# One row for the convolution's quantization, an embedding scaled before its maximum, a shorter routing chain, and new call orders in a token tower on eight cores

**Profile.** The page is one execution under the profiler, slowest core; times in us unless marked ns, Lnnn a source line. Parts: engine busy times, 40 slices in busy tenths (PEclk is TensorE's granted clock), DMA queues, the critical chain, the costliest instruction groups (busy, mean ns, idle before and its releaser), DMA issues.

```text
span 85.1 us, 1757 instructions; the slowest of 8 cores (84.2 to 85.1 us)
## 1 busy us (share of the span) xinstructions
PE 74.2 (87%) x498; PEld 46.5 (55%) x498; DVE 69.9 (82%) x320; ACT 57.4 (67%) x138; POOL 45.8 (54%) x107
## 2 busy tenths in 40 slices
PE   4978989999999999999999999999998998893300
PEld 3545959945458956795358596982642442330000
DVE  4279998997872687899997899999999996999950
ACT  2438444979989949996966799018899979690000
POOL 5087038505006606159410320985889998998970
PEclk9999999999999999999999999999999999999996
DMA  0307810000000000000000000000001100003033
GB/s 19 48 9 201 255 37 12 0 0 0 0 0 0 0 0 4 12 0 0 0 0 0 12 0 0 0 0 0 0 0 67 56 0 12 0 0 123 0 138 109
DMA packets 3469, 2.37 MB, mean 28 GB/s; under 512 B 482, under 2 KB 3072, under 8 KB 3460
## 3 DMA queue, kind: packets, MB, share of 16 engines
q1 hardware_dynamic: 3450, 2.25, 9.0%
q10 hardware_dynamic: 10, 0.01, 0.1%
HBM read 1.21 MB, written 1.05 MB: 27 GB/s over the span
## 4 chain that ended last, share of the span: by engine, by line
PE 50%; DVE 25%; POOL 10%; issue 4%; DMA 3%; ACT 2%; POOLq 1%; ACTq 1%; DVEq 0%
PE ps_o L561 13%; DVE acc L1276 10%; PE ps_s L544 6%; PE ps_y L628 5%; PE ps_s L522 4%; POOL half_sums L1650 4%; POOL out_sb L1666 3%; DMA y<-in_x_dram 3%; PE ps_o L491 2%; PE ps_a L506 2%; PE ps_o L470 2%; PE ps_y L460 2%; PE ps_a L531 2%; DVE acc L1265 2%; PE ps_y L378 2%
## 5 line engine op out<-in xcount | busy, mean ns | idle before, releaser
L561 PE MATMUL ps_o<-u,probs 128*128 128x129 f32 x128 | 15.5, 277 | 0.0
L561 PEld LDWEIGHTS ps_o<-u,probs 128*128 128x128 f32 x128 | 15.0, 192 | 0.9 <-ACT probs L843 0.6
L1276 DVE SCALAR_TENSOR_TENSOR acc<-ps_y,combine_y,acc 128x128 f32<-128x128 f32 x40 | 13.8, 345 | 1.1 <-PE ps_y L628 0.5
L870 ACT ACTIVATE y_odd<-ps_y,combine_y 128x128 f32<-128x128 f32 x40 | 11.4, 370 | 4.6 <-PE ps_y L628 4.5
L1650 POOL TENSOR_TENSOR half_sums<-y_odd 128x512 f32<-128x512 f32 (+1 forms) x9 | 10.3, 1147 | 4.0 <-ACT y_odd L870 4.0
L628 PE MATMUL ps_y<-expert_hi,h2T_hi 128*128 128x512 f16 x20 | 7.6, 380 | 1.9 <-DVE acc L1276 1.3
L1276 DVE SCALAR_TENSOR_TENSOR acc<-ps_s,combine_y,acc 128x128 f32<-128x128 f32 x24 | 8.3, 347 | 0.3
L843 ACT ACTIVATE probs<-th 128x1024 f32<-128x1024 f32 x8 | 8.4, 1054 | 0.2
L833 ACT ACTIVATE th<-ps_s,unscale 128x512 f32<-128x512 f32 x12 | 7.7, 682 | 0.6 <-PE ps_s L544 0.6
L628 PE MATMUL ps_y<-expert_hi,h2T_lo 128*128 128x512 f16 x20 | 7.6, 379 | 0.0
L628 PE MATMUL ps_y<-expert_lo,h2T_hi 128*128 128x512 f16 x20 | 7.6, 379 | 0.0
(11 more groups left out here) (264 smaller groups left out, 185.4 us busy)
## 6 DMA issues: line engine op xcount, KB each, us to landing
out_dram<-out_sb SPq DMA_DIRECT2D x3, 256.0 KB, 2.0
expert_w<-in_L_ffn_expert_w_dram SPq DMA_DIRECT2D x1, 512.0 KB, 5.8
beta_w<-in_L_ffn_beta_w_dram SPq DMA_DIRECT2D x1, 512.0 KB, 6.8
out_dram<-out_sb SPq DMA_DIRECT2D x2, 128.0 KB, 1.8
attn_w<-n_attention_weights_dram SPq DMA_DIRECT2D x1, 64.0 KB, 2.7
emb<-in_L_tok_emb_weight_dram SPq DMA_DIRECT2D x1, 56.0 KB
conv<-n_L_tok_conv_weight_dram ACTq DMA_DIRECT2D x1, 1.0 KB
emb<-in_L_tok_emb_weight_dram SPq DMA_DIRECT2D x1, 6.5 KB
```

The source lines that it names most:

```text
L561: last = nc.tensor.matmul(o, probs[b % 2][:, t, s * P:(s + 1) * P], u1[b][:, t, 0:D + 1], start=(t == 0), stop=(t == J - 1))
L870: last = nc.scalar.activation(y_odd[i // 2 % 4][:, i % 2, n, :], y, ACT.Copy, scale=combine_y[b][:, j, HE + n:HE + n + 1])
L1276: nc.vector.scalar_tensor_tensor(acc[b][:, j, :], y_slot(b, j)[0][0][:, e * D:(e + 1) * D], combine_y[b][:, j, e:e + 1], acc[b][:, j, :], ...
```

**Timings so far.**

| | before |
|---|---|
| time, median of 2 runs | 87.75 us (87.57 to 87.93) |
| time of the profiled execution | 86.82 us |
| its span, slowest core (the other seven) | 85.1 us (84.2 to 84.3) |
| busy: TensorE, VectorE, ScalarE, GpSimd | 74.2, 69.9, 57.4, 45.8 us |

**Computes.**

```python
# x: (32, 512) int32 tokens; vocabulary 125, D = 128, E = 8, TOP_K = 2
def fake_quant(w):
    scale = jnp.max(jnp.abs(w)) / 127.0
    wq = jnp.round(w / scale) * scale
    return w + jax.lax.stop_gradient(wq - w)

e = fake_quant(emb_weight)[jnp.clip(y, 0)]                  # (32, 512, 128)
x = jnp.pad(e, ((0, 0), (1, 0), (0, 0)))
h = relu(depthwise_conv(x, fake_quant(conv_weight)))        # two taps

u = layernorm(h)
scores = jnp.tanh((u @ attention_weights) @ u.T)            # (512, 512) for each sequence
h = h + softmax(scores) @ u

xf = layernorm(h)
logits = xf @ gate_w + mean(ins @ rmod_w)
rw, sel = top_k(softmax(logits), 2)
combine = sum(one_hot(sel, 8) * rw[..., None])
gam, bet = mean(ins @ gamma_w.T), einsum('nh,ehd->ed', ins, beta_w) / 16
mod = gam * (xf @ expert_w[e] + expert_b[e]) + bet[e]        # for every expert e
h = h + einsum('ne,end->nd', combine, mod)
```

**Change tried.** Four things are changed. (1) The convolution's taps are no longer turned into a column by TensorE, measured there, and spread again by a single-precision transpose: they are measured and quantized as one row of 256 numbers on one partition, by VectorE and one ScalarE operation, and half-precision products spread them. (2) The embedding is multiplied by 127/128 before its maximum is known, so the reciprocal is taken of the maximum itself, and the step is made separately. (3) Tokens arrive as 16 rows of 128 instead of 4 rows of 512. (4) Routing has 13 operations instead of 14: the second copy of the difference to the maximum, in the accumulation memory, is gone and the first one, in the main memory, is read. Its semaphores are one for each sequence, and so the routing of sequences 2 and 3 can stand interleaved. The order of calls is new on all four engines; the start, the part with sequences 2 and 3, and the end are shown.

```diff
-    H1_STEPS = 2 * QMAX * QMAX
+    EMB_UNIT = 128.0
+    H1_STEPS = 2 * QMAX * QMAX / EMB_UNIT
...
-        y = sb("y", [B, S], i32)
-        y_row = sb("y_row", [P, S], fp16)
+        y = sb("y", [B * J, P], i32)
...
+        route = [sem(f"route{b}") for b in range(B)]
         gexp_done = sem("gexp_done")
...
-        ROUTE = 14
+        ROUTE = 13
...
                     pe.wait_ge(onehot_ready[b - 2], 1)
-                nc.tensor.matmul(ps_y[b % 2][0:V, :], ident16[:, b:b + 1].to_broadcast([P, V]), y_row[:, :],
-                                 start=True, stop=True).then_inc(rows_mm, 1)
-
-            def turn_conv():
-
+                for q in range(J):
+                    row = b * J + q
+                    last = nc.tensor.matmul(ps_y[b % 2][0:V, q * P:(q + 1) * P],
+                                            ident16[:, row:row + 1].to_broadcast([P, V]), y_row[:, :],
+                                            start=True, stop=True)
+                last.then_inc(rows_mm, 1)
+
+            def spread_conv_step():
                 pe.wait_ge(one_made, 1)
-                pe.wait_ge(loaded["conv"], 16)
-                for k in range(2):
-                    last = nc.tensor.transpose(ps_o[0][:, k:k + 1], conv[:, k:2 * D:2], one[:, :])
-                last.then_inc(conv_mm, 1)
-
-            def spread_conv_max():
+                pe.wait_ge(conv_stepped, 1)
+                nc.tensor.transpose(ps_s[0][:, P:P + 1], conv_step[:, :].to_broadcast([1, P]), one[:, :])\
+                  .then_inc(conv_step_mm, 1)
+
+            def spread_taps():
+                pe.wait_ge(ident16_made, 1)
+                pe.wait_ge(taps_split, 1)
+                for part in range(2):
+                    last = nc.tensor.matmul(ps_s[1][0:V, 2 * part * D:2 * (part + 1) * D],
+                                            ident16[:, 0:1].to_broadcast([P, V]), taps[:, part, :, :],
+                                            start=True, stop=True)
+                last.then_inc(taps_mm, 1)
+
+            def spread_emb_max():
                 pe.wait_ge(ident_made, 1)
-                pe.wait_ge(conv_max_found, 1)
-                nc.tensor.transpose(ps_s[0][:, 0:P], conv_max[:, :].to_broadcast([P, P]), ident[:, :])\
-                  .then_inc(conv_max_mm, 1)
-
-            def spread_emb_max():
                 pe.wait_ge(emb_max_found, 1)
-                nc.tensor.transpose(ps_o[1][:, 0:V], emb_max[0:V, :].to_broadcast([V, P]), ident[0:V, 0:V])\
+                nc.tensor.transpose(ps_s[0][:, 0:V], emb_max[0:V, :].to_broadcast([V, P]), ident[0:V, 0:V])\
                   .then_inc(emb_max_mm, 1)
 
-            def spread_taps():
-                pe.wait_ge(taps_split, 1)
-                for part, columns in enumerate((taps_hi, taps_lo)):
-                    for k in range(2):
-                        at = (2 * part + k) * D
-                        last = nc.tensor.matmul(ps_s[1][0:V, at:at + D], columns[:, k:k + 1].to_broadcast([P, V]),
-                                                ident16[:, :], start=True, stop=True)
-                last.then_inc(taps_mm, 1)
-
             def spread_attn_max():
 
...
             experts(3, 0, 1)
+            turn_combine(3)
             experts(2, 2, 0)
             experts(3, 1, 1)
+            bias_rows(3)
             experts(2, 3, 0)
-            turn_combine(3)
+            experts(3, 0, 0)
             experts(3, 2, 1)
-            bias_rows(3)
             experts(3, 3, 1)
-            experts(3, 0, 0)
             experts(3, 1, 0)
             experts(3, 2, 0)
             experts(3, 3, 0)
...
             act.dma_start(conv[:, :], conv_weight.rearrange("d o k -> o (d k)")).then_inc(loaded["conv"], 16)
-            act.dma_start(y[:, :], tokens).then_inc(y_loaded, 16)
+            act.dma_start(y[:, :], tokens.rearrange("b (q t) -> (b q) t", q=J)).then_inc(y_loaded, 16)
 
 
             act.wait_ge(warm_made, 1)
             nc.scalar.activation(tables_in[:, :], warm[:, 0:1], ACT.Tanh)
+            def round_taps():
+                act.wait_ge(round_made, 1)
+                act.wait_ge(conv_stepped, 2)
+                nc.scalar.activation(taps_round[:, :, :], conv[:, :].rearrange("o (d k) -> o k d", k=2), ACT.Identity,
+                                     bias=rounder[:, :], scale=conv_inv[:, :]).then_inc(taps_rounded, 1)
+
             def one_hot_on_scalar(b):
 
                 act.wait_ge(tokens_made, 1)
...
 
+            round_taps()
...
+
+            def conv_steps():
+                dve.wait_ge(loaded["conv"], 16)
+                link(nc.vector.tensor_reduce(conv_top[:, :], conv[:, :], AX.X, ALU.max, apply_absolute_value=True))
+                nc.vector.tensor_scalar(conv_step[:, :], conv_top[:, :], 1.0 / QMAX, None, ALU.mult)\
+                  .then_inc(conv_stepped, 1)
+                dve.wait_ge(conv_stepped, 1)
+                nc.vector.reciprocal(conv_inv[:, :], conv_step[:, :]).then_inc(conv_stepped, 1)
+
+            def split_taps():
+                by_tap = conv[:, :].rearrange("o (d k) -> o k d", k=2)
+                dve.wait_ge(conv_stepped, 2)
+                link(nc.vector.tensor_scalar(taps_coarse[:, :, :], by_tap, conv_inv[:, :], COARSE * ROUND,
+                                             ALU.mult, ALU.add))
+                dve.wait_ge(taps_cleared, 1)
+                link(nc.vector.tensor_scalar(taps[0:1, 0, :, :], taps_coarse[:, :, :], COARSE * ROUND, None,
+                                             ALU.subtract))
+                dve.wait_ge(taps_rounded, 1)
+                nc.vector.scalar_tensor_tensor(taps[0:1, 1, :, :], taps_round[:, :, :], ROUND, taps[0:1, 0, :, :],
+                                               ALU.subtract, ALU.subtract).then_inc(taps_split, 1)
+
+            def quant_emb():
+                dve.wait_ge(emb_lifted_done, 1)
+                dve.wait_ge(emb_max_mm, 1)
...
+                link(nc.vector.tensor_reduce(quant_top[:, :], ps_s[0][:, 0:V], AX.X, ALU.max))
+                link(nc.vector.reciprocal(quant_inv[:, :], quant_top[:, :]))
+
+            def quantize_emb():
+                link(nc.vector.tensor_scalar(emb_q[0:V, :], emb_lifted[0:V, :], quant_inv[0:V, 0:1],
+                                             ROUND / EMB_UNIT,
...
+                                             ALU.mult, ALU.add))
+
+            def make_h_scale():
+                link(nc.vector.tensor_scalar(quant_step[:, :], quant_top[:, :], EMB_UNIT / QMAX, None, ALU.mult))
+                dve.wait_ge(conv_step_mm, 1)
+                nc.vector.tensor_tensor(h_scale[:, :], ps_s[0][:, P:P + 1], quant_step[:, :], ALU.mult)\
+                  .then_inc(h_scaled, 1)
 
             def measure_emb():
...
                   .then_inc(emb_max_found, 1)
-
-            def measure_conv():
-                dve.wait_ge(conv_mm, 1)
-                nc.vector.tensor_reduce(conv_max[:, :], ps_o[0][:, 0:2], AX.X, ALU.max, apply_absolute_value=True)\
-                  .then_inc(conv_max_found, 1)
-
-            def quant_conv():
-                dve.wait_ge(conv_max_mm, 1)
-                link(nc.vector.tensor_reduce(quant_top[:, 1:2], ps_s[0][:, 0:P], AX.X, ALU.max))
-                link(nc.vector.tensor_scalar(quant_step[:, 1:2], quant_top[:, 1:2], 1.0 / QMAX, None, ALU.mult))
-                link(nc.vector.reciprocal(quant_inv[:, 1:2], quant_step[:, 1:2]))
-
-            def quant_emb():
-                dve.wait_ge(emb_max_mm, 1)
-                link(nc.vector.tensor_reduce(quant_top[:, 0:1], ps_o[1][:, 0:V], AX.X, ALU.max))
-                link(nc.vector.tensor_scalar(quant_step[:, 0:1], quant_top[:, 0:1], 1.0 / QMAX, None, ALU.mult))
-                link(nc.vector.reciprocal(quant_inv[:, 0:1], quant_step[:, 0:1]))
-
-            def split_taps():
-                nc.vector.tensor_scalar(taps_coarse[:, :], ps_o[0][:, 0:2], quant_inv[:, 1:2], COARSE * ROUND,
-                                        ALU.mult, ALU.add)
-                link(nc.vector.tensor_scalar(taps_round[:, :], ps_o[0][:, 0:2], quant_inv[:, 1:2], ROUND,
-                                             ALU.mult, ALU.add))
-                link(nc.vector.tensor_scalar(taps_hi[:, :], taps_coarse[:, :], COARSE * ROUND, None, ALU.subtract))
-                nc.vector.scalar_tensor_tensor(taps_lo[:, :], taps_round[:, :], ROUND, taps_hi[:, :],
-                                               ALU.subtract, ALU.subtract).then_inc(taps_split, 1)
-
-            def quantize_emb():
-                link(nc.vector.tensor_scalar(emb_q[0:V, :], emb[0:V, :], quant_inv[0:V, 0:1], ROUND,
-                                             ALU.mult, ALU.add))
-
-            def make_h_scale():
-                nc.vector.tensor_tensor(h_scale[:, :], quant_step[:, 0:1], quant_step[:, 1:2], ALU.mult)\
-                  .then_inc(h_scaled, 1)
+                nc.vector.tensor_scalar(emb_lifted[0:V, :], emb[0:V, :], QMAX / EMB_UNIT, None, ALU.mult)\
```

(209 more changed lines are left out.)

182 lines of the change are left out of this document (72 added, 110 removed).

**After the run.** The edit cost 3.1% of the run time.

| | before | changed |
|---|---|---|
| time, median | 87.39 us (86.80 to 87.93, 10 runs) | 90.08 us (89.67 to 90.40, 11 runs) |
| ratio, 95% interval | | 1.031 (1.027 to 1.035): slower |
| span of the slowest core in the profiled execution | 85.1 us | 88.1 us |
| spans of its eight cores | seven at 84.2 to 84.3, one at 85.1 us | three at 84.2 to 84.5, five at 87.5 to 88.1 us |

A forecast was written before the change was run, and what follows sets the result against it. Bounds in turn: the embedding table at the start, then a full TensorE, near the end a full VectorE too. Gains 0.3 + 0.1 + 0.3 + 0.3 + 0.4 = 1.4 us take 87.75 to 86.3 us, range 84.9 to 87.7.

The forecast's parts named there:

- The start was to gain 0.3 us: Start: shorter token conversion and one link fewer, less three small operations ahead of the quantized embedding; net 0.3 us earlier.
- Its largest term: Start: the tokens' conversion of 0.60 us on four partitions now handles a quarter of the elements on each; 0.3 us.
- The link that was to save 0.1 us: Start: one link fewer behind the embedding's maximum on the way to the table; 0.1 us.
- Routing and orders were to gain 0.7 us: Reordering the middle 0.1 us, one routing operation gone four times 0.3 us, interleaved routing of sequences 2 and 3 0.3 us.
- the end 0.4 us: End: the last odd half goes ahead of GpSimd's three output sums, so it no longer waits for them; 0.4 us.
- VectorE's own last additions then set the end: End: with the odd half first, VectorE's last additions, not GpSimd, would finish the kernel; the ground for 0.4 us.
- The named way to the other side: Sequence 3's routing delays sequence 1's additions, banks free later, TensorE stalls; cost 1.9 us, giving 88.2 us.

**Why the time went up, and why the prediction was wrong.**

**The main cause.** The changed kernel took 90.08 us against 87.39 (ratio 1.031, 1.027 to 1.035), because TensorE ran at its low level, 1.2 GHz, until 12 to 14 us on most of the cores whose tokens landed late (GpSimd started on them at 4.0 us or later there, and at 3.1 or 3.2 us on the early cores). Its products with the embedding table start 106 ns apart there and 56 ns apart on the early cores; from the first of them to the first transpose behind them the slowest core took 7.97 us, an early one 5.53. With five more products of TensorE between the convolution's step and the tokens, whose result nobody reads, no core was over 87 us any more (46 of 96 were), and the kernel took 87.76 us, 1.004 of before. The kernel before had late tokens as well, on one core of the profiled execution, but they cost it 0.9 us there; they now cost 3.9 us. Over all executions on record the slowest core ended at 85.0 to 86.3 us before and ends at 87.6 to 88.4 us now.

**Why the new start loses the level.** On a late core it leaves TensorE idle twice: 1.00 us ahead of the tokens (0.59 us on the late core before) and 0.76 us ahead of the table (0.23 us before). Either one alone did not keep the level down. With the first filled and the second left, the kernel took 87.76 us. With the second filled and the first left, the level rose by about 9 us on all five late cores, on two of them before the filling began, and it took 88.34 us. The old start with four warming products (products whose result nobody reads) removed had 1.12 us of idle time ahead of the tokens but 0.23 ahead of the table on one late core; its level was up at 8.47 us there, on none of the eight traced cores later than about 10 us, and it took 87.83. Both gaps together do not always cost the level either: of 65 cores above 85.0 us 19 end at 85.2 to 86.2 us, where a late core at the high level would end. The first gap is longer because TensorE's list ahead of the tokens is over at 3.75 us instead of 4.30. The second is longer because the work from tokens to table lasts 3.22 us in both kernels and starts 0.15 us earlier now, while the table comes 0.37 us later: the product that spreads the embedding's maximum stands behind two groups of token products and three warming ones, where it was one warming product, and starts at 6.26 us instead of 5.99. Why both gaps together have this effect, and where the border lies, the runs do not show. The Trainium skill, "TensorE: Matmul & The Clock Gate", section "What's actually happening", puts it as "the default state is throttled, and activity releases the throttle"; the traces agree, as three warming products of 256 columns start 0.21 us apart at 5.19 us on the late core and 0.11 us apart at 5.28 us on the same core with the first gap filled.

**The start was to gain 0.3 us.** Its largest term was there on early cores only: the tokens' conversion took 0.28 us instead of 0.60, but 0.55 on the slowest core. The link that was to save 0.1 us, the step ahead of the reciprocal, is no link any more, but it still stands in VectorE's list ahead of the quantization. From the reduction of the embedding's maximum to the end of the first half of the table VectorE needed 1.78 us on the late core, from 6.79 to 8.57, where it had needed 1.76, from 6.44 to 8.20, and on an early core 1.82 us instead of 1.44, as four small operations now stand in between where one stood. VectorE took the maximum earlier, at 4.33 us instead of 4.83, but the product that spreads it waits its turn in TensorE's list (5.00 us instead of 5.18 on an early core, 6.26 instead of 5.99 on the late one). The first table product started at 7.35 us instead of 7.29 on an early core and at 8.71 instead of 8.34 on the slowest. The failed step is that the prediction treated what was taken off TensorE at the start as costing nothing; on the slowest core it cost 2.44 us between the first table product and the transpose, 7.97 us against 5.53. It read TensorE's busy share only behind the table, and did not ask at which level the products there would run once work ahead of them was gone.

**The slowest core sets the time.** The prediction worked out its start from the page, which is of the slowest core, and used the start of that one late core as if it were every core's. On seven of the eight cores TensorE did not wait for the tokens at all. In 35 executions of the kernel before 70 of 280 cores ended above 85.0 us, and 34 of the 35 had at least one such core, so a change that makes late tokens dearer shows in full, and one that helps only the early cores shows not at all. The 16 rows also made late cores more frequent, but that did not set the time: with the tokens as four rows again 2 or 3 of 8 cores ended above 85.0 us instead of 4 to 7, and the kernel still took 89.97 us.

**Routing and orders were to gain 0.7 us, the end 0.4 us.** From the first table product to the end, where these 1.1 us were to come from, core 0 took 76.85 us instead of 76.91: 0.49 us less up to the transpose, 0.43 us more behind it. VectorE did finish earlier, by more than 1.1 us. These are rows of core 0 at the end, before (spans of both kernels are 84.2 us there):

```profile
80.67 1.62 SPq L360 DMA_DIRECT2D out_dram<-out_sb  x2
...
81.64 0.29 DVE L1287 TENSOR_TENSOR out_sb<-acc,odd_sum 128x128 f32<-128x128 f32 x1 [0.93 <-POOL odd_sum L1656]
```

And after:

```profile
79.39 2.22 POOL L1672 TENSOR_TENSOR out_sb<-acc,odd_sum 128x256 f32<-128x256 f32 x3
80.06 0.29 DVE L1296 TENSOR_TENSOR out_sb<-acc,odd_sum 128x128 f32<-128x128 f32 x1
80.96 0.33 SPq L362 DMA_DIRECT2D out_dram<-out_sb  x1
81.64 0.84 SPq L367 DMA_DIRECT2D out_dram<-out_sb  x2
```

VectorE's last operation ends at 80.35 us instead of 81.93, 1.58 us earlier. But GpSimd now makes its three output sums after the last odd half, until 81.61 us, and three stores follow; the last issue ends at 82.48 us, where it ended at 82.29. The step "VectorE's own last additions then set the end" failed: GpSimd and the stores set it. Moving one of the three sums to VectorE did not help either, 87.72 us against 87.76, since the stores were close behind. So VectorE's gain did not reach the end of the kernel; how much of it came from the shorter routing and how much from the orders was not separated.

**The named way to the other side** was that the interleaved routing would stall TensorE. Its operations stand at 59.5 to 65.6 us on core 0 of the changed kernel. This is the stretch from 55 to 75 us on core 0, before and then after (from:to, length, busy us of PE, PEld, DVE, ACT, POOL, granted clock, DMA share, GB/s):

```profile
55.00:75.00 20.00, 18.77 (x110) 8.18 (x110) 18.98 (x92) 16.81 (x61) 17.29 (x31) 1.00 0.04 14
55.00:75.00 20.00, 18.67 (x107) 7.95 (x105) 19.47 (x92) 15.94 (x58) 16.31 (x29) 1.00 0.07 27
```

TensorE was busy 18.67 us there instead of 18.77, so the stall did not come. With the old start and the new orders the kernel took 86.25 to 88.17 us, all below 89.64, the lowest execution of the changed kernel. The kernel became slower, but not in this way.

**What to carry to other kernels.**

Products that only fill TensorE's time belong to the design: before work is taken off TensorE ahead of its first long stretch, look at what idle time is left there on the core with the latest input, and fill it. A few hundred nanoseconds off the start are worth less than the level of the clock behind it, here up to 2.4 us. And when the time is that of the slowest of several cores, compare cores of one execution before comparing kernels: two cores with the same program pointed to the cause here.

**What the runs showed of the hardware.**

- The same 8 KB transfer landed at two times within one execution, 0.93 us apart (GpSimd started on it at 3.12 us on one core and at 4.05 on another). Both shapes of the tokens have such cores, but 16 rows of 128 more of them: 20 of 32 traced cores, against 8 of 32 with 4 rows of 512.
- The column of the granted clock read 1.00 while products of 128 columns started 106 ns apart. At the start of a kernel the level is read from the spacing of the products.
- With TensorE kept busy, the level rose between about 5 and 7 us from one core to another of the same execution: with the gap ahead of the tokens filled, four products of 128 columns took 0.41 us at 5.03 us on core 5, and 0.66 us at 5.09 us on core 7.
